# Another order of the same work in the queues of two top-p attention steps of a four-layer graph network

### What is the reference?

```python
def _top_p_attention(X, W1, W2, W3):
    q = X @ W1.T @ W2.T
    k = X @ W3.T
    logits = q @ k.T / TAU
    probs = jax.nn.softmax(logits, axis=-1)
    idx = jnp.argsort(-probs, axis=-1)
    sp = jnp.take_along_axis(probs, idx, axis=-1)
    cs = jnp.cumsum(sp, axis=-1)
    keep_sorted = cs - sp < TOP_P            # TOP_P = 0.9
    ...
    A = probs * mask
    return A / jnp.maximum(A.sum(-1, keepdims=True), 1e-12)

R = S + jnp.eye(N, dtype=X.dtype)
R = R / R.sum(-1, keepdims=True)
Z = jnp.zeros_like(X)
Xf = X
Xa = X
for n in range(STEPS):                        # STEPS = 2
    A = _top_p_attention(Xa, W1, W2, W3)
    Xf = R @ Xf
    Xa = A @ Xa
    Z = Z + Xf @ U1[n].T + Xa @ U2[n].T
```

### What does the change do?

The same functions are called as before; only their order in the loops over the pairs differs, and each loop is now written out once for EVALS == 2 (step 0) and once for the other step. The constant that is added to the shifted scores of L2 before their exponential goes from 75 to 30. In words, for VectorE: `shape_of_row(r)` stands ahead of `choose(b - 2)` and `first_threshold(r)` behind it; in step 0 the first two units of tile a's logits are copied ahead of `pick_cuts` and the last two right behind it; in step 1 the last two are copied ahead of `first_update`; the first units of b are copied ahead of `mask(a - 2)`. ScalarE takes `log_mass` right behind `exponential(b)`. TensorE makes the logits ahead of the walks in step 0.

```diff
-WINDOWS, HEADROOM = 14, 75.0
+WINDOWS, HEADROOM = 14, 30.0
...
         @block.tensor
...
             for r in range(PAIRS + 1):
                 a, b = 2 * r, 2 * r + 1
-                if exists(r):
-                    walk(a)
-                if exists(r + 1):
-                    make_logits(a + 2, (0, 1))
-                if exists(r):
-                    end_walk(a)
-                if exists(r + 1):
-                    make_logits(a + 2, (2, 3))
-                if exists(r):
-                    walk(b)
-                if exists(r + 1):
-                    make_logits(b + 2, (0, 1))
-                if exists(r):
-                    end_walk(b)
-                if exists(r + 1):
-                    make_logits(b + 2, (2, 3))
-                if exists(r - 1):
-                    turn_and_multiply(a - 2)
-                    turn_and_multiply(b - 2)
+                if EVALS == 2:
+                    if exists(r + 1):
+                        make_logits(a + 2, (0, 1))
+                    if exists(r):
+                        walk(a)
+                    if exists(r + 1):
+                        make_logits(a + 2, (2, 3))
+                    if exists(r):
+                        end_walk(a)
+                    if exists(r + 1):
+                        make_logits(b + 2, (0, 1))
+                    if exists(r):
+                        walk(b)
+                    if exists(r + 1):
+                        make_logits(b + 2, (2, 3))
+                    if exists(r):
+                        end_walk(b)
+                    if exists(r - 1):
+                        turn_and_multiply(a - 2)
+                        turn_and_multiply(b - 2)
+                else:
+                    if exists(r):
+                        walk(a)
+                    if exists(r + 1):
+                        make_logits(a + 2, (0, 1))
+                    if exists(r):
+                        end_walk(a)
+                    if exists(r + 1):
+                        make_logits(a + 2, (2, 3))
+                        make_logits(b + 2, (0, 1))
+                    if exists(r):
+                        walk(b)
+                    if exists(r + 1):
+                        make_logits(b + 2, (2, 3))
+                    if exists(r):
+                        end_walk(b)
+                    if exists(r - 1):
+                        turn_and_multiply(a - 2)
+                        turn_and_multiply(b - 2)
...
         @block.scalar
...
                 if exists(r):
                     exponential(b)
-                if exists(r - 2):
-                    copy_turned(a - 3, range(4, NB if EVALS == 2 else 6))
-                if exists(r):
                     act.wait_ge(exped, b + 1)
                     nc.scalar.activation(log_mass[:, :], total[:, r % 2, :], ACT.Ln, scale=1.0 / NODES
                                          ).then_inc(logged, 1)
-                if exists(r - 2) and EVALS > 2:
-                    copy_turned(a - 3, range(6, NB))
+                if exists(r - 2):
+                    copy_turned(a - 3, range(4, NB))
...
         @block.vector
...
             for r in range(PAIRS + 2):
                 a, b = 2 * r, 2 * r + 1
-                if exists(r - 1):
-                    learn(r - 1, EVALS - 1)
-                    aim_high(r - 1)
-                    choose(a - 2)
-                if exists(r - 2):
-                    read_out(a - 4)
-                if exists(r - 1):
-                    find_candidates(a - 2)
-                    choose(b - 2)
-                if exists(r):
-                    shape_of_row(r)
-                    first_threshold(r)
-                if exists(r - 1):
-                    find_candidates(b - 2)
-                    pick_cuts(r - 1)
-                if exists(r + 1):
-                    copy_logits(a + 2, (0, 1))
-                if exists(r):
-                    read_walk(a)
-                    if EVALS > 2:
-                        first_update(r)
-                if exists(r - 2) and EVALS == 2:
-                    read_out(a - 3)
-                if exists(r) and EVALS == 2:
-                    first_update(r)
-                if exists(r + 1):
-                    copy_logits(a + 2, (2, 3))
-                if exists(r - 1):
-                    go_further(r - 1)
-                    mask(a - 2)
-                if exists(r + 1):
-                    copy_logits(b + 2, (0, 1))
-                if exists(r):
-                    for n in range(1, EVALS - 1):
-                        learn(r, n)
-                        next_threshold(r)
-                    if EVALS == 2:
-                        read_walk(b)
-                if exists(r - 2) and EVALS > 2:
-                    read_out(a - 3)
-                if exists(r - 1):
-                    mask(b - 2)
-                    if EVALS > 2:
-                        divisors(r - 1)
-                if exists(r + 1):
-                    copy_logits(b + 2, (2, 3))
-                if exists(r) and EVALS > 2:
-                    read_walk(b)
-                if exists(r - 1) and EVALS == 2:
-                    divisors(r - 1)
-                if exists(r + 1):
-                    find_tops(r + 1)
+                if EVALS == 2:
+                    if exists(r - 1):
+                        learn(r - 1, EVALS - 1)
+                        aim_high(r - 1)
+                        choose(a - 2)
+                    if exists(r - 2):
+                        read_out(a - 4)
+                    if exists(r - 1):
+                        find_candidates(a - 2)
+                    if exists(r):
+                        shape_of_row(r)
+                    if exists(r - 1):
+                        choose(b - 2)
+                    if exists(r):
+                        first_threshold(r)
+                    if exists(r - 1):
+                        find_candidates(b - 2)
+                    if exists(r + 1):
+                        copy_logits(a + 2, (0, 1))
+                    if exists(r - 1):
+                        pick_cuts(r - 1)
+                    if exists(r + 1):
+                        copy_logits(a + 2, (2, 3))
+                    if exists(r - 2):
+                        read_out(a - 3)
+                    if exists(r):
+                        read_walk(a)
+                        first_update(r)
+                    if exists(r - 1):
+                        go_further(r - 1)
+                    if exists(r + 1):
+                        copy_logits(b + 2, (0, 1))
+                    if exists(r - 1):
+                        mask(a - 2)
+                    if exists(r + 1):
+                        copy_logits(b + 2, (2, 3))
+                    if exists(r - 1):
+                        mask(b - 2)
+                        divisors(r - 1)
+                    if exists(r + 1):
+                        find_tops(r + 1)
+                    if exists(r):
+                        read_walk(b)
+                else:
+                    if exists(r - 1):
+                        learn(r - 1, EVALS - 1)
+                        aim_high(r - 1)
+                        choose(a - 2)
+                    if exists(r - 2):
+                        read_out(a - 4)
+                    if exists(r - 1):
+                        find_candidates(a - 2)
+                    if exists(r):
+                        shape_of_row(r)
+                    if exists(r - 1):
+                        choose(b - 2)
+                    if exists(r):
+                        first_threshold(r)
+                    if exists(r - 1):
+                        find_candidates(b - 2)
+                        pick_cuts(r - 1)
+                    if exists(r + 1):
+                        copy_logits(a + 2, (0, 1))
+                    if exists(r):
+                        read_walk(a)
+                    if exists(r + 1):
+                        copy_logits(a + 2, (2, 3))
+                    if exists(r - 2):
+                        read_out(a - 3)
+                    if exists(r):
+                        first_update(r)
+                    if exists(r - 1):
+                        go_further(r - 1)
+                    if exists(r + 1):
+                        copy_logits(b + 2, (0, 1))
+                    if exists(r - 1):
+                        mask(a - 2)
+                    if exists(r):
+                        learn(r, 1)
+                        next_threshold(r)
+                    if exists(r - 1):
+                        mask(b - 2)
+                    if exists(r + 1):
+                        copy_logits(b + 2, (2, 3))
+                    if exists(r - 1):
+                        divisors(r - 1)
+                    if exists(r + 1):
+                        find_tops(r + 1)
+                    if exists(r):
+                        read_walk(b)
```

(74 more changed lines are left out.)

### What did one profiled run look like?

The page is one execution under the profiler, slowest core; times in us unless marked ns, Lnnn a source line. Parts: engine busy times, 40 slices in busy tenths (PEclk is TensorE's granted clock), DMA queues, the critical chain, the costliest instruction groups (busy, mean ns, idle before and its releaser), DMA issues. The chain is left out here.

```text
span 3771.7 us, 59049 instructions
## 1 busy us (share of the span) xinstructions
PE 2851.0 (76%) x22324; PEld 2020.7 (54%) x22324; DVE 2569.9 (68%) x5634; ACT 1532.6 (41%) x1673; POOL 100.4 (3%) x192
## 2 busy tenths in 40 slices
PE   0395598898489688999999636788887767777873
PEld 0243397788444333444445524667676546666763
DVE  7405676667422456676666767889998488988986
ACT  7201377678200000000000116666665376767771
POOL 0000000000000000000000000100000010100100
PEclk9997798899699799999999868899998889988987
DMA  9580132222166392222221002211221111221110
GB/s 411 210 306 35 39 97 74 77 83 84 47 209 217 124 370 92 72 73 72 71 73 45 0 18 73 73 70 60 74 74 37 39 71 55 74 74 55 56 55 19
DMA packets 79506, 363.89 MB, mean 96 GB/s; under 512 B 13176, under 2 KB 19104, under 8 KB 65696
## 3 DMA queue, kind: packets, MB, share of 16 engines
q1 hardware_dynamic: 78016, 358.96, 27.5%
q10 hardware_dynamic: 1248, 1.98, 0.1%
HBM read 359.19 MB, written 1.70 MB: 96 GB/s over the span
## 5 line engine op out<-in xcount | busy, mean ns | idle before, releaser
L1621 ACT ACTIVATE ta_junk<-ta_p,ta_neg_thr 128x3327 bf16<-128x3327 f32 x182 | 558.9, 3071 | 98.9 <-DVE ta_neg_thr L1722 84.7
L1256 PE MATMUL psum<-sa_wa,h 128*128 128x512 f32 (+1 forms) x1092 | 523.9, 567 | 0.0
L721 PE MATMUL psum<-l_v,l_g 128*128 x8112 | 442.6, 195 | 40.9 <-DVE l_g L653 40.7
L1193 DVE SCALAR_TENSOR_TENSOR sa_wa<-sa_adj,psum 128x512 f32<-128x512 f32 (+1 forms) x546 | 344.0, 646 | 165.6 <-PE psum L1236 153.8
L684 ACT ACTIVATE l_sign<-l_lb,l_r 128x896 bf16<-128x896 f32 (+1 forms) x416 | 376.1, 977 | 82.6 <-DVE l_g L653 82.1
L721 PEld LDWEIGHTS psum<-l_v,l_g 128*128 128x128 bf16 x8112 | 371.0, 98 | 69.7 <-issue 43.6
L1517 PE MATMUL psum<-l_keys,ta_q 64*128 64x416 f32 x832 | 232.6, 684 | 137.1 <-DVE ta_p L1685 137.0
L1600 ACT COPY ta_pT<-psum 128x512 f32<-128x512 f32 (+1 forms) x364 | 189.8, 556 | 274.7 <-PE psum L1528 271.9
L1256 PEld LDWEIGHTS psum<-sa_wa,h 128*128 128x128 f32 x1092 | 204.2, 192 | 174.4 <-issue 148.3
L1528 PE MATMUL psum<-ident,ta_p 128*128 128x128 f32 x1352 | 209.2, 290 | 107.6 <-ACT ta_pT L1600 65.5
L1216 ACT COPY l_esT<-psum 128x512 f32<-128x512 f32 (+1 forms) x7 | 3.9, 556 | 624.9 <-PE psum L1226 624.9
(11 more groups left out here) (355 smaller groups left out, 4555.7 us busy)
## 6 DMA issues: line engine op xcount, KB each, us to landing
hT<-in_adj_tiles SPq DMA_DIRECT2D x52, 1664.0 KB, 6.8
degree_rows<-in_adj SPq DMA_DIRECT2D x26, 1664.0 KB, 12.0
pr_adj_l<-in_adjT SPq DMA_DIRECT2D x26, 1664.0 KB, 6.8
ss_adj<-in_adjT SPq DMA_DIRECT2D x52, 832.0 KB, 4.4
cw_adj<-in_adjT SPq DMA_DIRECT2D x52, 832.0 KB, 7.0
sa_adj<-in_adjT SPq DMA_DIRECT2D x156, 256.0 KB, 2.7
l_adj<-in_adjT SPq DMA_DIRECT2D x52, 448.0 KB, 3.3
l_adj<-in_adjT SPq DMA_DIRECT2D x52, 384.0 KB, 3.1
```

The lines of the kernel that those rows point to most:

```text
L721: last = nc.tensor.matmul(k.ps[:, i, cols], g[:, u, m, at] if m < H else mask[:, u, at], v[:, ds(j, 1), s, cols].rearrange("p o c -> p (o ...
L1193: nc.vector.scalar_tensor_tensor(wa[:, n % 2, h, 0:w], a[:, n % ring, 0:w], 0.0, k.ps[:, Q + h, 0:w], MIN if s else MAX, MUL).then_inc(m.w ...
L1256: nc.tensor.matmul(k.ps[:, ACC + h, 0:w], k.h[:, j, :], wa[:, n % 2, h, 0:w], start=s == 0 and j == 0, stop=False, skip_group_check=True). ...
L1621: nc.scalar.activation(junk[:, :], row_of(i), func, bias=neg_thr[:, i % 2:i % 2 + 1], accum_out=column).then_inc(counted, 1)
```

### What were the times without the change?

| | before |
|---|---|
| time, median of 3 runs | 3772.97 us (3770.88 to 3779.0) |
| profiled execution, its own time | 3773.43 us |
| its span | 3771.7 us |
| PE busy | 2851.0 us (76%) |
| DVE busy | 2569.9 us (68%) |
| ACT busy | 1532.6 us (41%) |
| first and last first-threshold (L1712), which mark the two steps | 2274.5 and 3636.1 us |

### What was expected?

The prediction took VectorE to bound both attention steps (134.97 and 132.85 of 150 us busy), so only its idle time could shrink. 26.5 + 4 - 2 - 8 = about 20 us saved gave 3753 us, between 3730 and 3772.

### What happened to the run time?

The kernel needs nearly the same time, 0.34% less.

The changed kernel takes 3761.05 us (median of 7 runs, 3756.43 to 3765.52), beside 3772.97 us: ratio 0.9966, 95% interval 0.9954 to 0.9978, so 12 us or 0.34% faster. The profiled execution took 3756.43 us and its span is 3754.6 us, 17.1 us less than the span before; that execution was the fastest of its seven, and some 5 us of the 17.1 are spread between executions.

What follows compares the result with a forecast made beforehand.

Steps and rivals of the forecast that it cites:

- Main cause: VectorE before the first threshold, both steps: the second `choose` (3.68 us) covers the 1.02 us wait for ScalarE in each pair.
- The whole idle time before the threshold, 26.5 us, goes: VectorE, both steps: all 26.5 us of waits for three small ScalarE operations, over 26 pairs, vanish.
- The shape will now wait for the logarithm, 0 to 0.3 us a pair in step 0 and about 1.3 us in step 1: VectorE's shape of the row, now before the second `choose`: new wait a pair, unless ScalarE comes earlier in step 1.
- Only half of step 1's 13 us is lost to that wait: VectorE in step 1: the new logarithm wait was expected to eat half of the 13 us gained there.
- Step 0 keeps its 13 us, and earlier logits and masks save 4 us more: VectorE: step 0's 13 us before the threshold stay gained; small waits saved by earlier logits and masks, estimated 4 us.
- The idle time behind the branch belongs to the branch itself and stays: VectorE behind the branch on the flag: 63.8 us of "issue" idle time, claimed unchanged by the new order.
- The rival, 3799 us by later exponentials: TensorE's work pushed back, VectorE waits 2 us per pair's logarithm: 26 us more; slower by over 0.2% given chance 0.09.
- The constant in L2: Exponential of L2's shifted scores: the new constant changes values, not instructions, and costs nothing.

### Why was the prediction right, and where its sum missed?

The forecast was 3753 us (3730 to 3772) and faster; the kernel took 3761.05 us, 12 us faster than before where 20 were forecast. Direction and main cause were right. The sum was too high by 8 us, because the later step (step 1) gave nothing.

**Main cause.** The gain is VectorE's idle time before the first threshold, regained in step 0. VectorE is the engine that sets the pace of both attention steps (132 to 136 of 150 us busy). It used to hand the shape of the row to ScalarE and wait 1.02 us for a chain of small operations on 128x2 values, in every pair. Now a `choose` of 3.68 us stands between the two, and ScalarE takes the logarithm that the shape needs right behind its second exponential. With this split alone, on the kernel before, it took 3759.94 us, 12.5 us less, the whole gain; with the split taken out of the changed kernel it took 3779.41 us, 18 us more than with it and 6 us more than the kernel before. Cut into stages, and without the idle time behind the branch on the flag (see below), the eleven full pairs of step 0 take 527 us before, 516 with the split alone, 519 with the whole change and 536 with the whole change but the split. In step 1 the same sums are 565, 569, 569 and 571: there the split gains nothing. No run has the split in step 0 alone.

**The whole idle time before the threshold, 26.5 us, goes: right.** 2.0 us are left, in the first pair of each step.

**The shape will now wait for the logarithm, 0 to 0.3 us a pair in step 0 and about 1.3 us in step 1: right.** In eleven pairs the changed kernel shows none in step 0 and 11.7 us in step 1, or 1.1 us a pair. It was read from two starts: the exponential of step 1 ended 1.1 us after the place to which the shape was moved, and nothing in the new order brought that exponential forward enough.

**Only half of step 1's 13 us is lost to that wait, so step 1 keeps some gain (the sum took off 8 us): wrong, and here lies the error of the sum.** Step 1 pays back all of it and more. The half had no row behind it, since by the prediction's own rows the new wait of 1.3 us was longer than the old one of 1.02. With the new order in step 1 alone the kernel took 3779.39 us, 7 us slower than before. Its eleven full pairs lost 11.2 us of waits for the threshold and 7.3 us for the second count, and gained 11.9 us for the logarithm and 10.4 us for logits. This last wait was not in the sum, which put earlier logits down as a saving: the copy of a tile's last logits was moved to 0.35 us behind the copy of its first, and TensorE had not made them by then. It is no plain slip of the order: with that copy put back behind the first update the kernel took 3773.34 us, 12 more than the changed one, because the walk of the next tile was held back and ScalarE waited 48.2 us for it in eleven pairs.

**Step 0 keeps its 13 us, and earlier logits and masks save 4 us more: near in the total, by other parts.** With the new order in step 0 alone the kernel took 3755.99 us, 16 us less. The first pair of step 0 is 5.2 us shorter, since there VectorE had 5.9 us to wait for the walk of tile b with nothing else to do, and that read now stands behind `find_tops`. Eleven full pairs gave only 3.2 us, where the split alone gave 9.8; but 5.8 and 1.9 us more idle time behind the branch stand against them. Without it they gave 9 and 12 us, so the other moves cost about 3 us there. Another 2.0 us fell between the steps, 4.6 in the eleven pairs of step 1 and 5.2 behind them, where the order is the old one in this kernel: 6.7 of those last 9.8 us are idle time behind the branch, and the rest lies behind the last full pair, where the kernel before and the one with 20 memsets more, whose order is the same, also differ by about 3 us without the branch.

**The idle time behind the branch belongs to the branch itself and stays: right in the sum, wrong in what it implied.** It is 63.8 us before and 61.8 after, but by chance: 4.6 us more in the eleven pairs of step 0, 4.2 less in those of step 1 and 2.4 less behind them. Behind the branch VectorE stands idle for about either 1.2 or 3.5 us, and which of them depends on where the code lies: 20 memsets put ahead of step 0, nearly hidden in another wait, changed the length in eight of 26 pairs, the sum from 63.8 to 59.6 us and the time to 3769.85 us, 3 us less. The Trainium skill, in "Runtime: NRT & Kernel Launch", section "Instruction fetch mechanics", says that instructions are fetched ahead in sequence in blocks of 16 KiB, and that a taken branch to a target outside the blocks held must wait for a fetch; two lengths that depend on the position agree with that, though no trace here shows the fetch itself. By this effect an estimated 4.2 of the 12.5 us of the split alone are such luck, and 2.0 of the 12 us of the changed kernel. Apart from it the split alone would be worth about 8 us and the whole change about 10, so that of the changed kernel's gain some 2 us may be the other moves', less than these runs can tell apart. These are rough figures, since other waits fill part of what a short idle time gives back: in step 0 of the changed kernel a pair with the long one takes 1.6 us more, not 2.3.

**The rival, 3799 us by later exponentials, did not come.** ScalarE had the logarithm ready for step 0, and TensorE's turned tiles made it wait less than before (72.8 us in eleven pairs of step 0, from 92.4).

**The constant in L2** was not run alone. The gain of the two steps' orders, each with the old constant, is 16.4 - 7.0 = 9.4 us, beside 11.9 us for the whole; the difference is within what the runs scatter. Nor do the traces show it: L2 lies ahead of step 0, whose `find_tops` starts at 2259.3 to 2269.6 us in the five kernels with 75 and at 2263.5 to 2269.7 us in the three with 30.

### What carries over to other kernels?

On the engine that sets the pace, put a long instruction between a question to another engine and the use of the answer. Then look at when the question can be asked at all: the wait goes away only if the question's own inputs are ready that much earlier, and if not (here the logarithm in step 1) it moves one instruction up. Moves of a few microseconds in a loop with a data-dependent branch should be judged only after the idle time behind the branch has been taken out of both traces, stage by stage: here it changed with the position of the code alone, and its sum over the run (63.8 and 61.8 us) hid changes of over 4 us in both steps.

### What did the runs show of the hardware?

A branch of VectorE that skips some 140 operations, each with its semaphore wait (two rows' searches of 22 rounds with three operations each, and a few more), and whose body did not run in any of the traces costs it 1.2 to 1.3 or 3.2 to 3.8 us of idle time each, 59.6 to 64.8 us in 26 uses, with the long wait in 12 to 14 of them. The pattern is the same pair by pair in two kernels that share VectorE's code up to the later step, and in three others that share another order up to there; 20 memsets ahead change it.
